# Ones on the diagonal of a weighted adjacency table, in place of products with the identity

**Profiler page.** The page is one execution under the profiler, slowest core; times in us unless marked ns, Lnnn a source line. Parts: engine busy times, 40 slices in busy tenths (PEclk is TensorE's granted clock), DMA queues, the critical chain, the costliest instruction groups (busy, mean ns, idle before and its releaser), DMA issues.

```text
span 5244.2 us, 74619 instructions
## 1 busy us (share of the span) xinstructions
PE 4734.3 (90%) x25659; PEld 2544.1 (49%) x25659; DVE 1572.7 (30%) x2983; ACT 1364.7 (26%) x2522; POOL 2487.6 (47%) x1708
## 2 busy tenths in 40 slices
PE   4555555999999999999999799999999999999999
PEld 3555555444444444444555345444444444444444
DVE  9999998100000001100332003113022030220742
ACT  7999999100000111111210002102021020110410
POOL 4888888888888888888888800000000000000100
PEclk7655556999999999999999899999999999999999
DMA  9999998899999999999899886785867858668477
GB/s 343 343 337 341 327 340 224 248 331 293 297 262 295 294 284 306 269 298 288 244 272 262 210 297 195 245 268 168 296 210 228 285 167 284 218 214 286 140 238 249
DMA packets 792328, 1402.59 MB, mean 267 GB/s; under 512 B 268308, under 2 KB 513000, under 8 KB 760808
## 3 DMA queue, kind: packets, MB, share of 16 engines
q1 hardware_dynamic: 552012, 1342.89, 77.3%
q0 software_dynamic: 225792, 0.70, 7.9%
q10 hardware_dynamic: 14364, 56.99, 2.9%
HBM read 1160.09 MB, written 240.26 MB: 267 GB/s over the span
## 4 chain that ended last, share of the span: by engine, by line
PE 42%; POOL 29%; issue 7%; DVE 0%; POOLq 0%; ACT 0%; DMA 0%; ACTq 0%; SPq 0%; DVEq 0%
PE psum L1046 33%; POOL C_adj L603 22%; POOL W_adj L603 7%; PE psum L994 2%; PE psum L996 2%; PE psum L1001 1%; PE psum L998 1%; PE psum L1026 0%; POOLq L597 0%; POOL arena L577 0%; PE psum L974 0%; PE psum L1141 0%; PE psum L1157 0%; PE psum L978 0%; PE psum L1137 0%
## 5 line engine op out<-in xcount | busy, mean ns | idle before, releaser
L1046 PE MATMUL psum<-arena 128*128 128x512 f16 (+3 forms) x14014 | 3668.3, 422 | 43.5 <-DMA arena<-C_adj 30.1
L1046 PEld LDWEIGHTS psum<-arena 128*128 (+2 forms) x14014 | 1669.7, 123 | 1983.4 <-issue 872.0
L603 POOL DMA_INDIRECT W_adj<-arena x784 | 1215.6, 1550 | 279.4 <-issue 241.7
L603 POOL DMA_INDIRECT C_adj<-arena x784 | 1217.5, 1553 | 240.3 <-issue 240.3
L854 POOL TENSOR_TENSOR arena<-arena 128x512 f32 (+1 forms) x13 | 21.6, 1665 | 1693.5 <-DVE arena L1639 1693.5
L477 DVE TENSOR_SCALAR_CACHE_REDUCE arena<-arena 128x2048 bf16<-128x2048 f32 (+5 forms) x294 | 571.9, 2006 | 0.0
L551 PE MATMUL psum<-arena 128*128 (+1 forms) x6664 | 211.3, 166 | 390.0 <-ACT arena L311 322.6
L303 ACT ACTIVATE arena<-arena 128x1280 bf16<-128x1280 f32 (+4 forms) x490 | 426.6, 880 | 40.9 <-ACT arena L311 28.2
L311 ACT ACTIVATE arena<-arena 128x1280 bf16<-128x1280 bf16 (+4 forms) x490 | 424.2, 866 | 0.0
L551 PEld LDWEIGHTS psum<-arena 128*128 128x128 bf16 x6664 | 207.1, 104 | 396.1 <-issue 356.3
L1908 DVE COPY arena<-psum 128x512 f32<-128x512 f32 (+1 forms) x39 | 23.2, 653 | 1002.7 <-PE psum L1103 1002.7
(11 more groups left out here) (278 smaller groups left out, 2476.8 us busy)
## 6 DMA issues: line engine op xcount, KB each, us to landing
arena<-C_adj SPq DMA_DIRECT2D x653, 384.0 KB, 3.8
arena<-C_adj SPq DMA_DIRECT2D x441, 512.0 KB, 4.6
arena<-W_adj SPq DMA_DIRECT2D x196, 1024.0 KB, 5.2
arena<-W_adj SPq DMA_DIRECT2D x163, 768.0 KB, 4.5
arena<-C_adj SPq DMA_DIRECT2D x294, 288.0 KB, 3.7
arena<-W_adj SPq DMA_DIRECT2D x98, 832.0 KB, 5.3
W_adj<-arena SPq DMA_DIRECT2D x24, 3200.0 KB
W_adj<-arena SPq DMA_DIRECT2D x24, 3072.0 KB
```

The lines of the kernel that those rows point to most:

```text
L603: return pool.indirect_dma_start(table, bass.IndirectOffsetOnAxis(idx[:, t:t + 1], 0), values[:, of:of + 1], None, compute_op=ALU.add)
L1046: ins = pe.matmul(psum[:, bank + b, 0:width], lhs, ring[:, slot, offset + b * BANK:offset + b * BANK + width], start=begin and part == 0, ...
```

**Starting point.**

| what | value |
|---|---|
| median of 3 runs | 5249.51 us (5244.81 to 5253.94) |
| span of the profiled execution | 5244.2 us |
| TensorE busy | 4734.3 us (90%) |
| GpSimd busy | 2487.6 us (47%) |
| adds into `W_adj`, GpSimd (784) | 1215.6 us, 1550 ns each; 241.7 us idle before them |
| adds into `C_adj`, GpSimd (784) | 1217.5 us, 1553 ns each; 240.3 us idle before them |
| longest wait of TensorE for a load of `C_adj` from 2850 to 3020 us | 29.2 us |
| chain that ended last: TensorE, GpSimd | 42%, 29% |

**Task.**

```python
dst = jnp.minimum((6250 * uniform((100000,)) ** 2.0).astype(jnp.int32), 49999)
...
src = jnp.concatenate([edge_index[0], jnp.arange(n_nodes)])
dst = jnp.concatenate([edge_index[1], jnp.arange(n_nodes)])
w = jnp.concatenate([edge_weights, jnp.ones((n_nodes,), edge_weights.dtype)])
deg = jax.ops.segment_sum(w, dst, num_segments=n_nodes)
dinv = jnp.where(deg > 0, jax.lax.rsqrt(deg), 0.0)
norm = dinv[src] * w * dinv[dst]
h = x @ W
msg = h[src] * norm[:, None]
out = jax.ops.segment_sum(msg, dst, num_segments=n_nodes) + b
```

**Patch.** The two loads that zero a zone are followed by one DMA that writes ones on the diagonal of the zone before it. GpSimd's batches wait for the new semaphore `w_looped` instead of the two of the zeros, with the same number of zones. The three stages that feed on `W_adj` lose their `selfs` flag; the last stage, on `C_adj`, keeps it.

```diff
+    w_looped = sems("w_looped")
...
+        def loops(done):
+
+            at_ = NP - P - ZONE * done
+            if at_ == NP - P:
+                to, of = W_adj[at_ * NP:DUMP, :].rearrange("(p k) o -> p (k o)", k=NP)[:, at_:NP], ident
+            else:
+                pair = 2 * P * (NP + 1)
+                to = W_adj[at_ * (NP + 1):at_ * (NP + 1) + pair, :].rearrange("(t r) o -> t (r o)", t=2)[:, 0:P * NP] \
+                    .rearrange("t (p k) -> p t k", k=NP)[:, :, 0:P]
+                of = ident.unsqueeze(1).to_broadcast([P, 2, P])
+            sp.wait_ge(w_looped, 16 * done) if done else sp.wait_ge(s["ident_set"], 2)
+            sp.dma_start(to, of).then_inc(w_looped, 16)
+
         for table, of, zeroed, zone in ((W_rows, zero, w_zeroed, ZONE), (C_rows, z16, c_zeroed, BANK)):
             for done, at_ in enumerate(reversed(range(0, NP, zone))):
                 width = min(zone, NP - at_)
                 for u, (c0, c1) in enumerate(halves):
                     if done:
                         sp.wait_ge(zeroed[u], 16 * done)
+                    elif table is C_rows:
+                        sp.wait_ge(w_zeroed[u], 16 * ZONE_COUNT)
                     sp.dma_start(table[:, c0:c1, at_:at_ + width],
                                  of[:, 0:width].unsqueeze(1).to_broadcast([P, c1 - c0, width])) \
                         .then_inc(zeroed[u], 16)
+                if table is W_rows and done:
+                    loops(done - 1)
+                elif table is C_rows and not done:
+                    loops(ZONE_COUNT - 1)
+        sp.wait_ge(w_looped, 16 * ZONE_COUNT)
         for u in range(2):
-            sp.wait_ge(w_zeroed[u], 16 * ZONE_COUNT)
             sp.wait_ge(c_zeroed[u], 16 * BLOCKS)
...
             if b <= ZONES:
-                for u in range(2):
-                    pool.wait_ge(w_zeroed[u], zeroed)
+                pool.wait_ge(w_looped, zeroed)
...
-    stages = [("start", None, (True, None, True)), ("gcn", 0, (True, None, True)), ("gcn", 1, (True, None, True)),
+    stages = [("start", None, (True, None, False)), ("gcn", 0, (True, None, False)), ("gcn", 1, (True, None, False)),
```

**Estimate beforehand.** Bound by GpSimd's indirect adds up to about 3012 us, then by TensorE. One zone (21.5 us) and some 2 us for DMAs of ones delay the last count some 23 us: 5249.5 + 23 = 5273 us, range 5262 to 5283.

**After the run.** The edit cost 0.51% of the run time.

The kernel after takes 5276.93 us (median of 4 runs, 5272.53 to 5279.15) against 5250.8 us before (4 runs, 5244.81 to 5253.94): a ratio of 1.0051, 95% interval 1.0037 to 1.0065, slower by some 26 us. The profiled execution has a span of 5270.6 us, 26.4 us more than before.

A forecast was written before the change was run, and what follows sets the result against it.

The forecast's parts named there:

- One zone, 21.5 us, on GpSimd's path: GpSimd's early batches: permission comes one zone later, a zone takes 21.5 us, so the third batch begins 21.5 us later.
- Nothing caught up later: GpSimd after the early batches: adds issue back to back up to the last, so the last count lands some 23 us later.
- Some 2 us more for the DMAs of ones: GpSimd's path up to the third batch: seven small DMAs of ones add some 2 us, a guess.
- The products are worth 81 us of TensorE: TensorE's three weighted stages: 147 float32 products removed, two records each, 294 times 0.275 us, about 81 us.
- None of that work reaches the end: TensorE ahead of its wait for the last counts: the removed work becomes a longer wait there, none shortening the time.
- The way to the other side: GpSimd's early waits are not for zeros, TensorE's 29.2 us wait is taken up: about 5225 us; faster by over 0.2%: 0.07.

**Why the time came out near the forecast, and which terms did not.**

The main cause of the measured loss (5250.8 to 5276.93 us, ratio 1.0051) is that GpSimd may begin a batch of edge adds (16 indirect DMAs) one zone later than before (a zone is 256 columns of the weighted table, zeroed by SyncE). The ones of a zone are issued behind the zeros of the next zone in the same queue and landed after 18.3 us; GpSimd now waits for the ones. Two runs show it from both sides. The kernel before, changed only so that each batch asks for one zone more, took 5268.57 us against 5247.96 (ratio 1.0037, 1.0023 to 1.0051). The kernel after, changed so that the zeros leave the diagonal's blocks out and the ones are written beside them, with no zone waiting for the next, took 5247.88 us (ratio 0.9997, 0.9987 to 1.0006). The later permission alone thus costs 20.6 of the 26.1 us; what makes up the other 5.5 us stays open.

Point by point:

- **One zone, 21.5 us, on GpSimd's path.** The prediction took the length of a zone as half the time between the starts of batches 1 and 2 (GpSimd's second and third), and read the waits before them as waits for zeros. The reading held: asking for one zone more moved both batches, with nothing else changed. The size was a little high. With that change alone they began some 19.6 us later (111.38 and 154.38 us against 91.73 and 134.80), so the zones that are added here take 2 us less than the mean of 21.5 us. In the kernel after the batches began 21.9 and 21.6 us later, which is that zone and 2 us more.
- **Nothing caught up later.** This held. GpSimd then issued adds one after another until the last, which landed 26.7 us later (from 3035.4 against 3008.7 us); from there to the end both kernels took the same 2235 us.
- **Some 2 us more for the DMAs of ones.** This was called a guess, and it has the size found at batch 2: that batch began at 156.42 us in the kernel after, and at 154.38 us in the kernel that only asks for one zone more. The four kernels traced whose batches ask for as many zones as before began it between 134.34 and 135.47 us, so 2.0 us is more than their spread. By the last add the distance had grown to 5.2 us (3035.4 against 3030.2 us), and in time the loss is 26.1 us instead of 20.6. The largest part of the growth is one pause of GpSimd, 7.63 us before the add at 525.72 us, where the kernel that only asks for one zone more paused 4.02 us before the same add. The same DMAs sent to a table that nobody reads, with the permissions and products of before, made 5.0 us by the medians, with an interval from nothing to some 9 us. That the DMAs of ones cause these 5 us is neither shown nor excluded. The forecast rise of 23 us is thus 3 us short of the 26 us measured: one term was some 2 us too large, the other some 3 us too small. The two errors lie on opposite sides, and that part of the closeness is luck.
- **The products are worth 81 us of TensorE.** This term was mis-sized, though it did not enter the sum. The prediction multiplied 294 records by 0.275 us, the median over products of both types, but records of successive products overlap. The wall time in which any of them was on TensorE, from 1080 to 2984 us before, is 34.85 us, as these windows show (us, busy and count of the products, clock, share of the DMA engines, GB/s):

```profile
1080.00:1500.00 420.00, 10.54 (x90) 0.99 1.00 300
1500.00:2000.00 500.00, 10.70 (x90) 1.00 0.98 290
2000.00:2500.00 500.00, 11.45 (x96) 1.00 1.00 290
2500.00:2984.00 484.00, 2.17 (x18) 0.99 0.94 261
```

  With the products left out and nothing else changed, TensorE came to its wait for the last counts 29.9 us earlier, near 35 and far from 81. The Trainium skill, in "Perfetto Trace Analysis" under "Tensor Engine Instruction (MATMUL, LD_WEIGHTS)", says that the end of such a record is estimated from the instruction and not observed. The trace agrees in so far as records of 0.275 us take 34.85 / 294 = 0.12 us of wall time each; how much of a record is estimate it does not tell.
- **None of that work reaches the end.** This held: with the products left out alone the kernel took 5247.04 us, ratio 1.0 (0.999 to 1.001). The wait for the last counts took it up, 29.2 us before and 59.0 us in that run. In the kernel after it is 60.0 us: the counts come 26.7 us later and TensorE arrives 3.9 us earlier (2980.5 against 2984.5 us), and not 30, mostly because it first loses 21.5 us in a new wait for the late adds into the weighted table.
- **The way to the other side.** The prediction's rival was that GpSimd's early waits are not for zeros, and that an early finish of TensorE lightens traffic and gives back its wait of 29.2 us, for some 5225 us (5249.5 - 29.2 is 5220). Neither half occurred: the batches moved with the zones, and in the kernel whose ones are written with no zone waiting for the next, TensorE came to its wait at 3014.1 - 61.3 = 2952.8 us, and went on at 3014.1 us, as before.

**What to carry to other kernels.**

A write that has to follow another write of the same place, and is issued behind the next large transfer, gives its permission one such transfer later; if the engine that waits for it has no slack afterwards, the whole transfer shows in the time. Writing disjoint blocks takes the order away, and with it the delay. Work that is cut ahead of a join pays only if its side is the one that arrives last, and what it frees is the wall time of its stretch, not the number of records times the length of one.

**What the runs showed of the hardware.**

GpSimd, which issues an add every 1.85 us, pauses at regular places, mostly 112 adds apart (seven batches, some 210 us): before the adds at 290.17, 501.77 and 713.14 us in the kernel before it stood 4.76, 4.01 and 3.47 us, and later, where a pause shows, 0.9 to 3.0 us. The places are the same, counted in adds, in all six kernels traced. In the kernel after one of the pauses was 7.63 us. The three long ones fall in the time in which the tables are zeroed, which ends at some 854 us; what they are was not tried.
